# TensorE's order of work inside a step of the two attention stages, and a filler matmul for the second score pair

## The chip, the cores and the metric

The kernel runs on one core of one Trainium2 chip. The metric is the time on the device in microseconds (us), from the first to the last instruction of the core plus the little that lies around it. The engines are named as the profile names them: PE is TensorE's matmuls and PEld its weight loads, DVE is VectorE, ACT is ScalarE, POOL is GpSimd, SP is SyncE (here it only issues DMAs).

## The reference

Input `x` is `[8, 128, 32, 32]`: 8 images, 128 channels, 1024 positions. Six residual blocks follow one another. The change touches the first and the third:

```python
# block 1: strip-window attention, twice (shift 0 and 2), two halves of the channels each
attn = softmax(einsum('whqc,whkc->whqk', q * scale, k)); o = einsum('whqk,whkc->whqc', attn, v) + lepe
# block 3: full attention over the 1024 positions, 16 heads of 8 channels
attn = softmax(einsum('bhqd,bhkd->bhqk', q, k)); out = einsum('bhqk,bhkd->bhqd', attn, v)
return out @ w_proj + b_proj
```

The other blocks (a depthwise convolution with a squeeze-and-excite gate, a mixture of 8 GELU experts, a local attention over 33 neighbours, a mixture of 8 SiLU experts) are left alone.

## The kernel before

Each block is a stage of its own, with a barrier after it. Two stages have the form that matters here: `window_attention` (8 images of 16 steps, 128 steps) and `token_attention` (8 images of 64 steps, 512 steps). In both, the engines have programs of their own that meet only at semaphores, and every engine goes through its program strictly in order.

A step `n` of an image handles four heads, `j` = 0 to 3. Head `j` lives on partitions 32j to 32j+31, so its score matmul uses a quarter of TensorE's rows, and matmuls of different heads can run side by side. For a step TensorE does this work:

- **S(a)**, `scores(n, a)`: transposed scores of the pair a=0 (heads 0, 1) or a=1 (heads 2, 3) into `st_ps[:, a]`. There is one such PSUM buffer for each pair, so it waits on `st_free[a]` until ScalarE has taken the pair's scores of step n-1. Ahead of S(0) stands `fill_array`: a 128x128 identity times 512 columns, whose result the scores overwrite. It computes nothing that is used.
- **M(j)**, `ahead(j)`: the plain scores of a unit of work two ahead, for their row maximum. They go to one of the three slots of `mx_ps` in turn, so each waits on `mx_free` until VectorE has reduced the use three before.
- **T**, `turn`: in one step of eight (token stage) or of four (window stage) a small transpose of the maxima, which takes a slot of `mx_ps` too.
- **V(n-1)**, `values(i, n - 1)`: probabilities times values, float32, into the one buffer `o_ps`. It waits on both `st_free` semaphores, which say that both exponentials of step n-1 are done, and on `o_free`, which says that ScalarE has copied out what `o_ps` held.

ScalarE's program for step n (`image` under `@block.scalar`) is E(0), E(1), that is the exponentials of the pairs into `PT` (two buffers, by the parity of n), and then `take(n-1)`, which copies `o_ps` away. In the window stage every step has a `take`; in the token stage one step in eight has. VectorE reduces the four M in the order 2, 3, 0, 1, with the copy of T between.

TensorE's order in a step is written out by hand in `image`:

```python
for a, pair in enumerate(PAIRS):          # PAIRS = ((2, 3), (0, 1))
    pe.wait_ge(st_free[a], ...)
    scores(n, a)
    for j in pair:
        ahead(j)
    ... turn, for a == 0 ...
values(i, n - 1)
```

So it is: fill, S(0), M(2), M(3), [T], S(1), M(0), M(1), V(n-1). S(0) with M(2) and M(3) occupies all four row groups, and so does S(1) with M(0) and M(1). At step 3 of an image, five float32 matmuls (`warm_up`) stand ahead of S(0). The last image has no M in its last units.

Of the kernel before, what the change touches and what calls it, by code (L numbers as in the profile page):

```python
# [34 lines left out]
HALF = N // 2  # L35
# [330 lines left out]
def fill_array(nc, out, ident, rows):  # L366

    nc.tensor.matmul(out, ident[:], rows, start=True, stop=True)  # L368
# [8 lines left out]
def window_attention(chip, X, qk_scr, v_scr, d_scr, ident, identf):  # L377
# [10 lines left out]
    nc = chip.nc  # L388
    U, S, STEPS, TURN = 4, 2, 16, 1
# [25 lines left out]
    with chip.stage() as ctx:  # L415
        QK = chip.buf(ctx, "QK", [C, U, 2, S, N], F16)
        QS, KS = QK[:, :, 0], QK[:, :, 1]
# [13 lines left out]
        st_ps = chip.psum(ctx, "st_ps", [C, 2, 2, HALF])  # L431
# [16 lines left out]
        with nc.Block() as block:  # L448
# [84 lines left out]
            @block.tensor  # L533
            def _(pe):
                def rows(buf, u, s, j, count):
                    return buf[32 * j:32 * j + count, u, s]

                def max_scores(u, n, j, use):

                    for w in range(4):  # L540
                        at = slice((n % 2 * 4 + w) * C, (n % 2 * 4 + w + 1) * C)
                        mm = nc.tensor.matmul(mx_ps[:, use % 3, w * C:(w + 1) * C],  # L542
                                              rows(QS, u, n // 2 % 2, j, STACK)[:, at],
                                              rows(KS, u, n // 2 % 2, j, STACK)[:, at], start=True, stop=True)
                    mm.then_inc(mx_ready, 1)

                def turn(use):
                    nc.tensor.transpose(mx_ps[:, use % 3, 0:C // 2].bitcast(F16), mp[:].rearrange("p c n -> p (c n)"),
                                        ident[:]).then_inc(mx_ready, 1)

                def scores(n, a):
                    u, s = n // 4, n // 2 % 2
                    if a == 0:
                        fill_array(nc, st_ps[:, a, 1], ident, KS[:, u, s, 0:HALF])
                    for w in range(4):
                        at = slice((n % 2 * 4 + w) * C, (n % 2 * 4 + w + 1) * C)
                        for e in range(2):
                            mm = nc.tensor.matmul(st_ps[:, a, e, w * C:(w + 1) * C], rows(KS, u, s, 2 * a + e, ROWS)[:, at],  # L558
                                                  rows(QS, u, s, 2 * a + e, ROWS)[:, at], start=True, stop=True)
                    mm.then_inc(st_ready[a], 1)  # L560

                def values(i, n):
                    u, s = n // 4, n // 2 % 2
                    if n % 4 == 0:
                        pe.wait_ge(va_done, i * U + (u + 1))
                    for a in range(2):
                        pe.wait_ge(st_free[a], i * STEPS + (n + 2))
                    pe.wait_ge(o_free, i * STEPS + (n + 1))
                    for w in range(4):
                        for j in range(4):  # L570
                            mm = nc.tensor.matmul(o_ps[32 * j:32 * j + 32, w * C:(w + 1) * C],  # L571
                                                  VA[:, u % 2, n % 2 * 4 + w, 2 * j + s, :],
                                                  PT[:, n % 2, j, w * C:(w + 1) * C], start=True, stop=True)
                    mm.then_inc(pv_done, 1)

                use = 0
                for u in range(2):
                    pe.wait_ge(qk_loaded[u], 64)
                    for n in range(4):
                        for j in (2, 3, 0, 1):  # L580
                            pe.wait_ge(mx_free, use + 1)
                            max_scores(u, n, j, use)
                            use += 1
                        if use == 20:
                            pe.wait_ge(split, 3)
                            pe.wait_ge(mx_free, use + 1)
                            turn(use)
                            use += 1

                def image(i, kind):  # L590
                    for n in range(STEPS):
                        u = n // 4
                        with_max = kind != "last" or u < 2
                        if n % 4 == 0:
                            pe.wait_ge(rows_loaded[u % 2], i * 64 + (u // 2 * 32 + 32))
                            if with_max:
                                pe.wait_ge(qk_loaded[(u + 2) % 4], i * 64 + (64 if u < 2 else 128))
                        def ahead(j):
                            if with_max:
                                use = LEAD + MX[kind][n, j]  # L600
                                pe.wait_ge(mx_free, i * PER + (use + 1))
                                max_scores((u + 2) % 4, n, j, use)

                        for a, pair in enumerate(PAIRS):
                            pe.wait_ge(st_free[a], i * STEPS + (n + 1))
                            if n == WARM_AT and a == 0:
                                warm_up(nc, st_ps[:, a, 0], identf, X)
                            scores(n, a)
                            for j in pair:
                                ahead(j)  # L610
                            if a:
                                continue
                            if n % 4 == TURN and (kind != "last" or u < 3):
                                pe.wait_ge(split, i * 12 + (3 * u + 6))
                                for c in TURNS[u]:
                                    use = LEAD + MX[kind]["turn", u, c]
                                    pe.wait_ge(mx_free, i * PER + (use + 1))
                                    turn(use)
                        if n:
                            values(i, n - 1)  # L620
                        elif kind != "first":
                            values(i - 1, STEPS - 1)

                periods(pe, image)
                values(LAST, STEPS - 1)

# [149 lines left out]
def token_attention(chip, X, dram, qk_scr, v_scr, d_scr, ident, identf, bias):  # L776
# [10 lines left out]
    nc = chip.nc  # L787
    K, G, KT, TURN, PROJ = 4, 8, 8, 3, 24
    PAIRS = ((2, 3), (0, 1))
    STEPS = G * KT  # L790
# [18 lines left out]
    def st_use(n, a, kind):  # L809

        return n if a or kind == "first" else n - 1 + (n >= PROJ)

    def st_per(a):
        return STEPS if a else STEPS + 1

    with chip.stage() as ctx:
# [32 lines left out]
        with nc.Block() as block:  # L849
# [75 lines left out]
            def _(pe):  # L925
# [13 lines left out]

                def scores(n, a):  # L940
                    g, kt = n // KT, n % KT
                    if a == 0:
                        fill_array(nc, st_ps[:, a, 1], ident, KS[:, g // 2, 0:HALF])
                    for e in range(2):
                        mm = nc.tensor.matmul(st_ps[:, a, e], rows(KS, g // 2, 2 * a + e, ROWS)[:, kt * C:(kt + 1) * C],  # L945
                                              rows(QS, g // 2, 2 * a + e, ROWS)[:, g % 2 * HALF:(g % 2 + 1) * HALF],
                                              start=True, stop=True)
                    mm.then_inc(st_ready[a], 1)
# [38 lines left out]
                def image(i, kind):  # L987
                    for n in range(STEPS):
# [8 lines left out]
                        def ahead(j):  # L997
                            if with_max:
                                use = LEAD + MX[kind][n, j]
                                pe.wait_ge(mx_free, i * PER + (use + 1))  # L1000
                                max_scores((g + 2) % G, n, j, use)

                        for a, pair in enumerate(PAIRS):
                            pe.wait_ge(st_free[a], i * st_per(a) + (st_use(n, a, kind) + 1))
                            if n == WARM_AT and a == 0:
                                warm_up(nc, st_ps[:, a, 0], identf, X)
                            scores(n, a)
                            for j in pair:
                                ahead(j)
                            if a:  # L1010
                                continue
                            if n % KT == TURN and (kind != "last" or g < G - 1):
                                use = LEAD + MX[kind]["turn", g]
                                pe.wait_ge(split, i * 24 + (3 * g + 6))
                                pe.wait_ge(mx_free, i * PER + (use + 1))
                                turn(use)
                        if n:
                            values(i, n - 1, kind)
                        elif kind != "first":
                            values(i - 1, STEPS - 1, "mid")  # L1020

                periods(pe, image)
                values(LAST, STEPS - 1, "mid")
# [1210 lines left out]
```

## Time and profile before

| | |
|---|---|
| median of 3 runs | 4332.66 us (4330.0 to 4343.4) |
| the profiled execution | 4330.0 us; span 4328.1 us |
| mean granted TensorE clock | 0.918 of full speed |
| PE busy | 3475.9 us (80%) |
| DVE busy | 2491.5 us (58%) |
| ACT busy | 1932.5 us (45%) |
| POOL busy | 840.6 us (19%) |
| score matmuls, window / token stage | 2048 / 2048 |
| fill matmuls, window / token stage | 128 / 512 |

Busy times are sums over the whole program, which runs through stages with quite different limits. The two attention stages lie at 333 to 860 us and at 1215 to 2820 us of the span. In a timeline row the columns are start, duration, engine, line of the kernel, operation, tiles written and read, their shapes and count; the bracket at the end is the engine's idle time before the row and what ended it. A row with a count above one merges overlapping or adjoining instructions.

### The profile page before, as it was taken

How to read it: one execution, taken by the hardware profiler on the slowest of the kernel's cores; microseconds unless marked ns; L12 is line 12 of the kernel's file. 1: busy time of each engine (PE TensorE's matmuls, PEld its weight loads, DVE VectorE, ACT ScalarE, POOL GpSimd, SP SyncE). 2: the span in 40 equal slices, each digit the busy share in tenths (PEclk: the TensorE clock that was granted, in tenths of full speed). 3: DMA queues.
4: the chain of work that ended last, by engine and by line, in shares of the span. 5: the costliest groups of instructions: out<-in, count | busy, mean ns of one | idle time of the engine just before them, and what ended most of it. 6: DMA issues, size and time to landing. Idle time of an engine off the chain costs nothing. (4 is left out here: it accounts for less than half of the span.)

```text
span 4328.1 us, 73701 instructions
## 1 busy us (share of the span) xinstructions
PE 3475.9 (80%) x24603; PEld 1555.9 (36%) x24603; DVE 2491.5 (58%) x4085; ACT 1932.5 (45%) x2321; POOL 840.6 (19%) x861
## 2 busy tenths in 40 slices
PE   6988777747687877777777777778987839999999
PEld 4655454414311111111111111153366714444444
DVE  3237565555588787787878788533458423333333
ACT  1216565611146666666656666633432213232322
POOL 0001323310000000000000000004410015555555
PEclk9988787968789999999999999979998869999999
DMA  4543444300500000000000000004400032223221
GB/s 137 142 117 89 99 95 100 83 13 2 173 10 14 19 15 22 17 19 20 14 20 14 21 18 15 10 1 154 152 20 0 0 112 80 79 82 98 82 83 47
DMA packets 137576, 247.68 MB, mean 57 GB/s; under 512 B 34809, under 2 KB 47265, under 8 KB 136801
## 3 DMA queue, kind: packets, MB, share of 16 engines
q1 hardware_dynamic: 137312, 243.98, 19.6%
q8 instruction: 188, 3.08, 0.3%
q14 instruction: 76, 0.61, 0.0%
HBM read 171.55 MB, written 56.62 MB: 53 GB/s over the span
## 5 line engine op out<-in xcount | busy, mean ns | idle before, releaser
L1073 DVE TENSOR_REDUCE mxv<-mx_ps 128x1 f32<-128x512 f32 x2048 | 1279.8, 682 | 303.2 <-PE mx_ps L932 303.1
L1048 ACT ACTIVATE PT<-st_ps 128x1024 f32<-128x1024 f32 x1024 | 993.0, 1021 | 507.2 <-PE st_ps L945 505.2
L932 PE MATMUL mx_ps<-KS,QS 24*128 24x512 f16 x2048 | 543.3, 396 | 309.4 <-DVE mxv L1073 292.9
L959 PE MATMUL o_ps<-PT,VA 128*32 128x512 f32 x4096 | 555.1, 614 | 1.1 <-ACT PT L1048 0.9
L1916 DVE TENSOR_TENSOR u<-h_ps,s 128x512 f32<-128x512 f32 x352 | 243.4, 691 | 541.1 <-ACT s L1891 493.8
L1953 POOL TENSOR_TENSOR hg<-u,gb 128x512 f32<-128x512 f32 x352 | 451.4, 1284 | 378.7 <-DVE u L1916 301.0
L1891 ACT ACTIVATE s<-h_ps 128x512 f32<-128x512 f32 x352 | 210.1, 597 | 595.3 <-PE h_ps L1865 595.3
L667 DVE TENSOR_REDUCE mxv<-mx_ps 128x4 f32<-128x512 f32 x512 | 319.9, 683 | 191.9 <-PE mx_ps L542 191.5
L1873 PE MATMUL y_ps<-hg,w 128*128 128x512 f32 x704 | 360.7, 596 | 55.2 <-POOL hg L1953 55.1
L945 PE MATMUL st_ps<-QS,KS 26*128 26x512 f16 x2048 | 332.8, 388 | 10.9 <-issue 9.9
L932 PEld LDWEIGHTS mx_ps<-KS,QS 24*128 24x128 f16 x2048 | 137.4, 91 | 561.0 <-DVE mxv L1073 525.5
L643 ACT ACTIVATE PT<-st_ps 128x1024 f32<-128x1024 f32 x256 | 249.2, 1024 | 123.1 <-PE st_ps L558 116.8
L1863 PE MATMUL h_ps<-xh,wh 128*128 128x512 f16 x704 | 268.7, 382 | 32.8 <-DVE xl L1909 32.0
L1864 PE MATMUL h_ps<-xl,wh 128*128 128x512 f16 x704 | 268.6, 382 | 0.0
L1865 PE MATMUL h_ps<-xs,wl 128*128 128x512 f16 x704 | 268.3, 381 | 0.0
L363 POOL TENSOR_TENSOR mt<-nm,less 128x16 f32<-128x16 f32 x64 | 13.8, 216 | 1301.0 <-DVE nm L1078 1300.8
L542 PE MATMUL mx_ps<-QK 24*128 24x128 f16 x2048 | 163.5, 245 | 76.9 <-DVE mxv L667 58.5
L368 PE MATMUL st_ps<-KS,ident 128*128 128x512 f16 x512 | 202.1, 395 | 23.4 <-issue 13.8
L368 PEld LDWEIGHTS st_ps<-KS,ident 128*128 128x128 f16 x512 | 49.0, 96 | 454.6 <-issue 426.1
L363 POOL TENSOR_TENSOR VA<-VS,unit 128x512 f32<-128x512 f32 (+1 forms) x64 | 52.8, 825 | 698.3 <-DMA VS<-v 605.4
L1873 PEld LDWEIGHTS y_ps<-hg,w 128*128 128x128 f32 x704 | 132.2, 191 | 117.4 <-issue 51.0
L571 PE MATMUL o_ps<-PT,VA 128*32 128x128 f32 x4096 | 162.3, 307 | 2.4 <-ACT OR L636 2.3
(231 smaller groups left out, 4242.6 us busy)
## 6 DMA issues: line engine op xcount, KB each, us to landing
gb<-g SPq DMA_DIRECT2D x64, 512.0 KB, 3.7
gb<-g SPq DMA_DIRECT2D x16, 2048.0 KB
QK<-qk SPq DMA_DIRECT2D x128, 192.0 KB
qk<-hl SPq DMA_DIRECT2D x80, 256.0 KB, 3.3
RB<-d SPq DMA_DIRECT2D x48, 256.0 KB, 3.4
qk<-hl SPq DMA_DIRECT2D x64, 128.0 KB, 3.2
v<-vs SPq DMA_DIRECT2D x32, 256.0 KB, 3.2
VS<-v SPq DMA_DIRECT2D x32, 256.0 KB, 2.9
```

What stands on the lines that cost most here:

```text
L368: nc.tensor.matmul(out, ident[:], rows, start=True, stop=True)
L667: nc.vector.tensor_reduce(mxv[:, u % 2, j, n // 2 % 2, at:at + 4], mx_ps[:, slot].rearrange("p (w k) -> p w k", w=4), AX.X, ALU.max).then_ ...
L932: nc.tensor.matmul(mx_ps[:, use % 3, :], rows(QS, g // 2, j, STACK)[:, t * C:(t + 1) * C], rows(KS, g // 2, j, STACK)[:, half * HALF:(half ...
L945: mm = nc.tensor.matmul(st_ps[:, a, e], rows(KS, g // 2, 2 * a + e, ROWS)[:, kt * C:(kt + 1) * C], rows(QS, g // 2, 2 * a + e, ROWS)[:, g ...
L959: mm = nc.tensor.matmul(o_ps[32 * j:32 * j + 32, :], VA[:, g // 2 % 2, kt, j, :], PT[:, n % 2, j, :], start=(kt == 0), stop=(kt == KT - 1))
L1048: nc.scalar.activation(PT[:, n % 2, 2 * a:2 * a + 2], st_ps[:, a], ACT.Exp, scale=1.0 / SHIFT ** 2).then_inc(st_free[a], 1)
L1073: nc.vector.tensor_reduce(mxv[:, g % 2, j, t, half:half + 1], mx_ps[:, slot], AX.X, ALU.max).then_inc(mx_free, 1)
L1863: nc.tensor.matmul(out, wh[:, m, c, :], xh[:, s], start=True, stop=False)
L1864: nc.tensor.matmul(out, wh[:, m, c, :], xl[:, s], start=False, stop=False)
L1865: mm = nc.tensor.matmul(out, wl[:, m, c, :], xs[:, s], start=False, stop=True)
L1873: nc.tensor.matmul(y_ps[:, s], w2[:, c, :], hg[:, m % HG_SLOTS], start=(c == 0), stop=(c == CHUNKS - 1)).then_inc(y_steps, 1)
L1953: nc.gpsimd.tensor_tensor(hg[:, n % HG_SLOTS], u[:, n % H_SLOTS], gb[:, s, tile], ALU.mult).then_inc(gated, 1)
```

## The change

Both stages get the same edit in `scores` and in TensorE's `image`. The fill matmul is now issued ahead of S(1) too. M of the pair's first head moves ahead of the wait for `st_free` and of the scores. And `values` moves from the end of the step into the pass for a=0, ahead of S(1). The new order is M(2), fill, S(0), M(3), [T], V(n-1), M(0), fill, S(1), M(1). The programs of the other engines and the numbering of the slots are as before.

```diff
                 def scores(n, a):
-                    if a == 0:
-                        fill_array(nc, st_ps[:, a, 1], ident, ...)
+                    fill_array(nc, st_ps[:, a, 1], ident, ...)
...
                         for a, pair in enumerate(PAIRS):
+                            ahead(pair[0])
                             pe.wait_ge(st_free[a], ...)
                             if n == WARM_AT and a == 0:
                                 warm_up(nc, st_ps[:, a, 0], identf, X)
                             scores(n, a)
-                            for j in pair:
-                                ahead(j)
+                            ahead(pair[1])
                             if a:
                                 continue
                             if n % KT == TURN and ...:
                                 ...
                                 turn(use)
-                        if n:
-                            values(i, n - 1, kind)
-                        elif kind != "first":
-                            values(i - 1, STEPS - 1, "mid")
+                            if n:
+                                values(i, n - 1, kind)
+                            elif kind != "first":
+                                values(i - 1, STEPS - 1, "mid")
```

## Rows read from the trace of the kernel before

**Rows 1.** Busy PE, PEld, DVE, ACT, POOL, then clock, DMA: window stage, token stage.
```profile
333.00:860.00 527.00, 406.62 (x8286) 261.53 (x8289) 318.56 (x535) 322.65 (x384) 161.12 (x187) 0.83 0.42 93
1215.00:2820.00 1605.00, 1263.11 (x8816) 308.33 (x8815) 1253.42 (x2121) 1038.03 (x1096) 94.37 (x235) 0.98 0.06 17
```

**Rows 2.** The page's costliest groups: token stage's exponentials (busy, mean ns, idle before).
```profile
L1048 ACT ACTIVATE PT<-st_ps 128x1024 f32<-128x1024 f32 x1024 | 993.0, 1021 | 507.2 <-PE st_ps L945 505.2
```

**Rows 3.** Timeline of one step of the token stage, PE, ACT and DVE.
```profile
1602.10 0.39 PE L368 MATMUL st_ps<-KS,ident 128*128 128x512 f16 x1
...
1602.42 0.39 PE L945 MATMUL st_ps<-QS,KS 26*128 26x512 f16 x2
...
1602.43 0.60 PE L932 MATMUL mx_ps<-KS,QS 24*128 24x512 f16 x3
...
1602.66 0.38 PE L945 MATMUL st_ps<-QS,KS 26*128 26x512 f16 x2
1602.85 1.94 ACT L1048 ACTIVATE PT<-st_ps 128x1024 f32<-128x1024 f32 x2 [0.91 <-PE st_ps L945]
1602.89 2.48 DVE L1073 TENSOR_REDUCE mxv<-mx_ps 128x1 f32<-128x512 f32 x4 [0.36 <-PE mx_ps L932]
...
1603.64 0.39 PE L932 MATMUL mx_ps<-KS,QS 24*128 24x512 f16 x1 [0.60 <-DVE mxv L1073]
...
1603.95 1.06 PE L959 MATMUL o_ps<-PT,VA 128*32 128x512 f32 x8
...
1604.95 0.39 PE L368 MATMUL st_ps<-KS,ident 128*128 128x512 f16 x1
```

**Rows 4.** Timeline, token stage: fill matmuls at both ends of eight steps.
```profile
1573.02 0.39 PE L368 MATMUL st_ps<-KS,ident 128*128 128x512 f16 x1
...
1596.40 0.39 PE L368 MATMUL st_ps<-KS,ident 128*128 128x512 f16 x1
```

**Rows 5.** Timeline, token stage: the last exponentials and the last V.
```profile
2799.19 1.94 ACT L1048 ACTIVATE PT<-st_ps 128x1024 f32<-128x1024 f32 x2 [0.23 <-PE st_ps L945]
...
2801.28 1.06 PE L959 MATMUL o_ps<-PT,VA 128*32 128x512 f32 x8 [0.87 <-ACT PT L1048]
```

**Rows 6.** Timeline of one step of the window stage.
```profile
562.11 0.39 PE L368 MATMUL st_ps<-QK,ident 128*128 128x512 f16 x1
...
562.43 0.23 PE L558 MATMUL st_ps<-QK 26*128 26x128 f16 x2
...
562.93 1.94 ACT L643 ACTIVATE PT<-st_ps 128x1024 f32<-128x1024 f32 x2
...
563.68 0.39 PE L542 MATMUL mx_ps<-QK 24*128 24x128 f16 x4 [0.57 <-DVE mxv L667]
...
564.00 1.08 PE L571 MATMUL o_ps<-PT,VA 128*32 128x128 f32 x32
565.02 0.10 PEld L368 LDWEIGHTS st_ps<-QK,ident 128*128 128x128 f16 x1 [0.21 <-issue]
```

**Rows 7.** Timeline, end of the window stage, steps without M.
```profile
844.55 2.01 ACT L643 ACTIVATE PT<-st_ps 128x1024 f32<-128x1024 f32 x2
...
846.37 0.67 ACT L636 COPY OR<-o_ps 128x512 f32<-128x512 f32 x1
...
847.19 1.08 PE L571 MATMUL o_ps<-PT,VA 128*32 128x128 f32 x32 [0.17 <-ACT OR L636]
```

**Rows 8.** Timeline, window stage: SP's rows DMA, the stall, low-clock steps, image boundary.
```profile
500.61 1.22 SPq L461 DMA_DIRECT2D QK<-mT  x2
...
510.41 0.60 PE L368 MATMUL st_ps<-QK,ident 128*128 128x512 f16 x1 [5.40 <-DMA QK<-mT]
...
519.92 0.61 PE L368 MATMUL st_ps<-QK,ident 128*128 128x512 f16 x1
...
524.32 0.61 PE L368 MATMUL st_ps<-QK,ident 128*128 128x512 f16 x1
...
531.08 0.61 PE L368 MATMUL st_ps<-QK,ident 128*128 128x512 f16 x1 [3.36 <-issue]
```

More of the change, by code:

```diff
@@ L552, in scores @@
                     u, s = n // 4, n // 2 % 2
-                    if a == 0:
-                        fill_array(nc, st_ps[:, a, 1], ident, KS[:, u, s, 0:HALF])
+                    fill_array(nc, st_ps[:, a, 1], ident, KS[:, u, s, 0:HALF])
                     for w in range(4):
@@ L618, in image @@
                                     turn(use)
-                        if n:
-                            values(i, n - 1)
-                        elif kind != "first":
-                            values(i - 1, STEPS - 1)
+                            if n:
+                                values(i, n - 1)
+                            elif kind != "first":
+                                values(i - 1, STEPS - 1)
                 periods(pe, image)
@@ L941, in scores @@
                     g, kt = n // KT, n % KT
-                    if a == 0:
-                        fill_array(nc, st_ps[:, a, 1], ident, KS[:, g // 2, 0:HALF])
+                    fill_array(nc, st_ps[:, a, 1], ident, KS[:, g // 2, 0:HALF])
                     for e in range(2):
@@ L1003, in image @@
                         for a, pair in enumerate(PAIRS):
+                            ahead(pair[0])
                             pe.wait_ge(st_free[a], i * st_per(a) + (st_use(n, a, kind) + 1))
@@ L1007, in image @@
                             scores(n, a)
-                            for j in pair:
-                                ahead(j)
+                            ahead(pair[1])
                             if a:
@@ L1016, in image @@
                                 turn(use)
-                        if n:
-                            values(i, n - 1, kind)
-                        elif kind != "first":
-                            values(i - 1, STEPS - 1, "mid")
+                            if n:
+                                values(i, n - 1, kind)
+                            elif kind != "first":
+                                values(i - 1, STEPS - 1, "mid")
                 periods(pe, image)
```

## The prediction

> **What bounds the kernel now.** I read the busy time by stretch first. The token stage takes 1605 us for 512 steps and the window stage 527 us for 128; both hold part of their span in which no engine is full, since PE, DVE and ACT are busy 79%, 78% and 65% of the token stage [rows 1]. So a step is set by a loop of waits between engines, not by one engine's work, and the timeline of one step is the view to read.
>
> The step in [rows 3] runs from fill to fill, 1602.10 to 1604.95, 2.85 us. The fill starts at 1602.10. S(0), M(2), M(3) start together at 1602.42, S(1) and M(0) a wave later at 1602.66, because they use row groups that the first wave holds. M(1) is the fourth M of the step and there are three slots, so it waits for VectorE's first reduction and starts at 1603.64; PE stood idle for 0.60 us, and the bracket names DVE. V follows at 1603.95 and the next fill at 1604.95. The loop is therefore 0.32 (fill to scores) + 0.47 (M(2) to its reduction at 1602.89) + 0.75 (to M(1)) + 0.31 (M(1) to V) + 1.00 (V to fill) = 2.85. ScalarE is not in it: the two exponentials of this step start at 1602.85 and are over at 1604.79, and V(n), which needs them, only comes behind the whole next step's S and M, about 2 us later. ScalarE idles 0.91 us in each step [rows 3], 505 us over the stage, for PE's scores [rows 2].
>
> Eight steps with one T take 23.38 us [rows 4]: seven times 2.85 and one of 3.43, so T costs 0.58.
>
> The window stage has the same loop at 2.91 us [rows 6]. It also has a stall of 5.40 us before step 12 of an image, where the split maxima come back by DMA too late, and 3.36 us at the image boundary, after each of which the fill takes 0.61 instead of 0.39 us and a step 4.40 instead of 2.91 [rows 6, 8]: TensorE is then at the lower of its two clock levels, 1.2 GHz. The stage's mean clock is 0.83, the token stage's 0.98 [rows 1]. The stall stands in six of the eight images; one is shown.
>
> **What the change removes.** With M(2) ahead of the fill and V between M(3) and M(0), VectorE's first reduction is long done when M(1) comes. The 0.60 us of waiting goes. So does T's 0.58, as T now stands in front of V, which will be seen to wait.
>
> **What it adds.** V(n-1) moves ahead of S(1) of step n. V(n-1) needs the exponential of the second pair of step n-1, called E(1). S(1) of step n needs the same one. Before, S(1) went as soon as E(1) was over and V came later; now V, M(0) and a fill lie between E(1) of one step and S(1) of the next. That is a closed loop: S(1), E(1), V, M(0), fill, S(1). There is only one score buffer per pair, so nothing breaks it. Its pieces in the token stage:
>
> - S(1) to the start of E(1): 0.43, from scores at 1602.42 and exponential at 1602.85 [rows 3].
> - E(1): 1.02 [rows 2].
> - end of E(1) to V: 2799.19 + 1.94 = 2801.13, V at 2801.28, so 0.15 [rows 5].
> - V to the next PE instruction: 1.00 [rows 3].
> - M(0) alone to the fill: no row shows a row-tiled matmul followed by one over the full array. The nearest is M(1) to V, 0.31. Bounds: 0.24, the spacing of the two waves (1602.42 to 1602.66), and 0.42, that plus twice what M(1) to V has on top of a wave. I take 0.31, the same kind of transition. Below nothing is excluded, as PE issues in order.
> - fill to scores: 0.32 [rows 3].
>
> Sum 3.23 us, 0.38 above 2.85. Does anything else take longer? PE's own work between S(1) and V is one wave 0.24, M(2) 0.31, fill 0.32, S(0) with M(3) 0.31: 1.18 against 0.43 + 1.02 + 0.15 = 1.60 in the loop. So M(2), the first fill, S(0), M(3) and even T (about 0.2 more) are free, hidden behind E(1), with 0.42 to spare. If that cover were gone they would cost 1.18 - 0.24. VectorE needs 2.48 for four reductions [rows 3], less than 3.23, and the slots come back in time: M(0) wants the reduction of the step before's M(1), over some 1.2 us after S(1), while M(0) comes at 2.6.
>
> Two waves of row tiles follow each other at 0.24, while scores behind a full-array fill of the same 512 columns come at 0.32 [rows 3]. The Trainium skill (TensorEngine Tiling, Key Properties) says that changing the tiling mode drains TensorE; this order has six changes between full array, row tiles and column tiles in a step where there were three. By that rule, the trace agrees, the loop is 3.23; were such changes free, with M(0) and the fill at 0.24 each, it would be 3.08.
>
> Token stage, from [rows 2 to 5]:
> - 512 x 0.38 = +195.
> - T no longer shows: 63 x 0.58 = -37.
> - once in eight steps ScalarE copies `o_ps` behind E(1), and the next V waits for that copy, as it is in-order behind E(1) and V needs the buffer. In [rows 7] the second exponential starts at 844.55 + 2.01 - 1.02 = 845.54, the copy at 846.37 and V at 847.19, so 1.65 from E(1) to V in place of 1.17: 63 x 0.48 = +30.
> - The warm-up and the image boundary fall in the same slack of 0.42: 15 x -0.42 = -6.
> - 16 steps of the last image have no M; ScalarE alone set them, two exponentials in 1.94 [rows 5], about 2.1. They become 3.23 - 0.31 = 2.92. Above the 0.38 already counted: +8.
> Together +190.
>
> Window stage. Here every step has the copy, so the loop is 0.50 (scores 562.43 to exponential 562.93 [rows 6]) + 0.83 (E(1) to copy) + 0.67 (copy) + 0.15 (to V) [rows 7] + 1.02 (V to fill [rows 6]) + 0.32 (M(0), from M(1) to V, 563.68 to 564.00) + 0.32 (fill to scores) = 3.81, against 2.91. The 120 steps with M: 90 x 0.90 + 30 with T at 0.90 - 0.58, +91. The last 8 without M, about 2.4 by the pieces of [rows 7] and 3.5 after: +9. Against it: the rows DMA is issued at 500.61, in the step behind T's, and the fill that waits for it starts at 510.41, 9.8 us later [rows 8]; three steps of 3.81 are 11.4 where three of 2.91 were 8.7, so the stall of 5.40 goes (six times, -32), and with it the drop of the clock for the four steps behind it, 1.49 each [rows 6, 8], if nothing else lowers it: 6 x 4 x 1.49 = -36. Boundaries and warm-ups fall in PE's slack, about -10. Together +22.
>
> At the lower clock V, M(0) and fills take twice as long on PE and ScalarE's pieces don't; I count the same difference there. The second fill as such costs only what it adds to the loop, its 0.32, since the first one left it. SP's and POOL's programs are not touched; every DMA is issued at the same point of the same program, and they gain time.
>
> Sum: 4330 + 190 + 22 = 4542 on the profiled execution's own time. The median of the runs lies 2.7 above it: 4545.
>
> **The rivals.**
>
> *The wait for E(1) is covered anyway.* This is the one on the other side. If E(1) is over when PE has done M(2), fill, S(0), M(3), PE's own work decides: 1.18 + 1.00 + 0.31 + 0.32 = 2.81 a step. Token: 512 x -0.04 = -20, T falls from 0.58 to its 0.2, -24. Window: -0.1 x 128 = -13, T -11, stall and clock -68. Time about 4200. It decides from the point where S(1) to V is under 1.18, that is E(1) ready 0.42 sooner than [rows 2, 3, 5] say; nothing in the trace hints at that.
>
> *A shorter loop.* If the release to V is as short as that from VectorE to M(1) (a reduction takes about 0.65, four of them 2.48, so 1603.54 to 1603.64, 0.10) and M(0) and the fill cost a wave each: 0.43 + 1.02 + 0.10 + 1.00 + 0.24 + 0.24 = 3.03. Then token 92 - 37 + 30 - 6 + 8 = +87, window 22 - 128 x 0.21 = -5, 4415 beside the runs' median.
>
> *Dearer switches.* Three more changes of mode at 0.1 above the rows' price, two of them in the loop, give 3.43 and 4.01: 640 x 0.20 = +128, 4673. For it: no row has this order. Against it: the two transitions that are shown cost 0.1.
>
> *The window stage stays slow.* If the stall stays, or the boundary keeps the clock down through more of the image, -68 falls away: 4613. For it: a step of 3.8 with the same useful work keeps the array less busy. Against it: the second fill.
>
> *Gain and loss cancel,* within 0.3% (which is about what a measurement can tell from no change): token's +0.38 would have to be +0.02. Only between the first two rivals.
>
> **How the numbers follow.** Forecast 0.60, wait covered 0.05, shorter loop 0.12, dearer switches 0.10, window slow 0.10, cancel 0.03. Predicted 4545. The range runs from near the shorter loop to near the dearer switches, 4430 to 4650. Faster 0.05, same 0.03, slower 0.92.
>
> **What would show it.** In the token stage the distance from S(1) of one step to the next should be near 3.23, with PE idle 0.3 to 0.5 us right before V, and the bracket of V naming ACT, where M(1)'s bracket named DVE. The steps with T should be as long as the others. V behind a copy should name `OR`. In the window stage V should name ACT `OR` in every step, at about 3.8. The fill before step 12 should have no wait for the DMA. The prediction is wrong if V shows no idle time before it, if the step is under 2.9, or if the fills at 0.39 turn to 0.61 through the token stage.

## The result

The changed kernel takes 4556.75 us (median of 4 runs, 4534.22 to 4561.75) against 4332.26 us: ratio 1.0503, 95% interval 1.0462 to 1.0543. The profiled execution took 4556.71 us with a span of 4554.6, which is 226.5 more than the span before. The forecast was 4545, 212 above the 4332.66 it started from (190 for the token stage, 22 for the window stage).

The two stages account for it. The first fence has the exponentials of the changed kernel, grouped by tile (count, minimum, median and maximum in ns, first and last start in us). The second has waits of its token stage (us in total, times, the longest). The third has the wait of M(1) in the token stage of the kernel before.

```profile
L1046 ACT ACTIVATE PT<-st_ps x1024: 1017/1023/1044, 1274.8 to 3025.5; 128x1024 f32<-128x1024 f32 x171
L642 ACT ACTIVATE PT<-st_ps x256: 1018/1024/1046, 337.5 to 920.6; 128x1024 f32<-128x1024 f32 x128
```

```profile
ACT PT L1046 <- PE st_ps L943: 710.5, 538, 6.6
...
PEld o_ps L957 <- ACT PT L1046: 212.7, 367, 1.1
...
PE o_ps L957 <- ACT PT L1046: 107.9, 368, 1.2
```

```profile
PE mx_ps L932 <- DVE mxv L1073: 291.9, 553, 1.0
```

From first to last exponential the token stage takes 1750.7 us where it took 1582.4 (+168.3), and the window stage 583.1 where it took 522.8 (+60.3). The two sum to 228.6; everything else is 2 us shorter. The wait of M(1) for VectorE, 291.9 us before, is down to 1.0 us, and in its place stands V, which waits for ScalarE's `PT`. ScalarE's own idle time before its exponentials went up from 505 [rows 2] to 710 us, though its work is the same. A lower clock is not what made the kernel slower: the mean granted clock of the token stage is 0.97 (before 0.98), that of the window stage 0.85 (before 0.83).

The timeline of one token step of the changed kernel, from the looped middle images (PE, ACT and DVE):

```profile
1651.90 0.39 PE L943 MATMUL st_ps<-QS,KS 26*128 26x512 f16 x2
...
1652.33 1.94 ACT L1046 ACTIVATE PT<-st_ps 128x1024 f32<-128x1024 f32 x2 [1.21 <-PE st_ps L943]
...
1652.43 0.39 PE L368 MATMUL st_ps<-KS,ident 128*128 128x512 f16 x1
...
1652.75 0.39 PE L943 MATMUL st_ps<-QS,KS 26*128 26x512 f16 x2
...
1653.40 1.06 PE L957 MATMUL o_ps<-PT,VA 128*32 128x512 f32 x8 [0.26 <-ACT PT L1046]
...
1654.40 0.38 PE L931 MATMUL mx_ps<-KS,QS 24*128 24x512 f16 x1
...
1654.72 0.39 PE L368 MATMUL st_ps<-KS,ident 128*128 128x512 f16 x1
1654.82 2.57 DVE L1071 TENSOR_REDUCE mxv<-mx_ps 128x1 f32<-128x512 f32 x4 [0.48 <-PE mx_ps L931]
...
1655.04 0.39 PE L943 MATMUL st_ps<-QS,KS 26*128 26x512 f16 x2
```

S(1) starts at 1651.90 and the next S(1) at 1655.04: 3.14 us, against 2.85 [rows 3]. Between them lie 0.43 to E(1), 1.02 for it, 0.05 from its end to V at 1653.40 (the release of V), 1.00 to M(0), 0.32 to the fill and 0.32 to S(1). M(2), the first fill, S(0) and M(3) all lie between S(1) and V, and PE still idles 0.26 us there by the bracket. (The two exponentials that the ACT row merges are E(1) of one step and E(0) of the next.)

In the first and the last image, whose code is not in a loop, the release from E(1) to V is slower, and the step is 3.23:

```profile
1399.58 1.94 ACT L1046 ACTIVATE PT<-st_ps 128x1024 f32<-128x1024 f32 x2 [1.30 <-PE st_ps L943]
...
1400.75 1.07 PE L957 MATMUL o_ps<-PT,VA 128*32 128x512 f32 x8 [0.35 <-ACT PT L1046]
...
1403.98 1.06 PE L957 MATMUL o_ps<-PT,VA 128*32 128x512 f32 x8 [0.35 <-ACT PT L1046]
```

E(1) ends at 1399.58 + 1.02 = 1400.60 and V starts at 1400.75, 0.15 later, as in [rows 5].

A token step with ScalarE's copy, and two steps of the window stage:

```profile
1657.10 1.06 PE L957 MATMUL o_ps<-PT,VA 128*32 128x512 f32 x8 [0.81 <-ACT OR L1030]
```

```profile
514.71 1.08 PE L570 MATMUL o_ps<-PT,VA 128*32 128x128 f32 x32 [0.61 <-ACT OR L635]
...
518.45 1.08 PE L570 MATMUL o_ps<-PT,VA 128*32 128x128 f32 x32 [0.79 <-ACT OR L635]
```

V in the token step comes 3.70 us behind the V before it (1653.40), and it names the copy. In the window stage each V names the copy, and the steps are 3.74 us apart, with T (514.71) as without. The rows around step 12 of an image and the image boundary, answering to [rows 8]:

```profile
523.53 0.39 PE L368 MATMUL st_ps<-QK,ident 128*128 128x512 f16 x1
...
525.47 0.39 PE L542 MATMUL mx_ps<-QK 24*128 24x128 f16 x4 [1.20 <-DMA QK<-mT]
525.79 0.39 PE L368 MATMUL st_ps<-QK,ident 128*128 128x512 f16 x1
...
527.96 0.61 PE L368 MATMUL st_ps<-QK,ident 128*128 128x512 f16 x1
...
547.13 0.60 PE L542 MATMUL mx_ps<-QK 24*128 24x128 f16 x4 [5.14 <-issue]
547.66 0.61 PE L368 MATMUL st_ps<-QK,ident 128*128 128x512 f16 x1
```

The stall for the rows DMA is down from 5.40 to 1.20 us here. Over all images there were six such stalls before, 34.7 us together; there are four now, 8.1 us together, the longest 2.97. The fills still go to 0.61 us, the lower clock level, within that step (525.79 to 527.96). The idle time at this image boundary is 5.14 where it was 3.36; it is the longest of the five boundaries that have one, which sum to 20.9 us where they summed to 17.0. Into and out of the looped images (from the first image, and to the last) there is no such idle time in either kernel.

### The profile page after: what moved, and what is told of

Its sections match the earlier page's. It is cut to its first block and busy times, and to the rows that moved or that the text cites. A ratio compares the mean times of both kernels' runs of the same rounds, so it can differ in the third digit from the quotient of the medians.

```text
span 4554.6 us, 74651 instructions
## 1 busy us (share of the span) xinstructions
PE 3870.5 (85%) x25243; PEld 1648.1 (36%) x25243; DVE 2549.4 (56%) x4085; ACT 1923.6 (42%) x2321; POOL 840.2 (18%) x861
## 5 line engine op out<-in xcount | busy, mean ns | idle before, releaser
L1071 DVE TENSOR_REDUCE mxv<-mx_ps 128x1 f32<-128x512 f32 x2048 | 1315.2, 685 | 413.8 <-PE mx_ps L931 413.5
L1046 ACT ACTIVATE PT<-st_ps 128x1024 f32<-128x1024 f32 x1024 | 1003.6, 1022 | 710.7 <-PE st_ps L943 710.5
L931 PE MATMUL mx_ps<-KS,QS 24*128 24x512 f16 x2048 | 731.7, 397 | 30.3 <-DMA QS<-qk 16.4
L666 DVE TENSOR_REDUCE mxv<-mx_ps 128x4 f32<-128x512 f32 x512 | 332.9, 685 | 231.8 <-PE mx_ps L542 229.5
L368 PE MATMUL st_ps<-KS,ident 128*128 128x512 f16 x1024 | 406.0, 396 | 6.8 <-ACT TX L1036 6.2
L943 PE MATMUL st_ps<-QS,KS 26*128 26x512 f16 x2048 | 404.4, 392 | 0.0
L642 ACT ACTIVATE PT<-st_ps 128x1024 f32<-128x1024 f32 x256 | 263.9, 1031 | 270.8 <-PE st_ps L557 269.8
L542 PE MATMUL mx_ps<-QK 24*128 24x128 f16 x2048 | 206.8, 240 | 48.5 <-issue 20.9
L368 PEld LDWEIGHTS st_ps<-KS,ident 128*128 128x128 f16 x1024 | 97.7, 95 | 353.8 <-issue 344.1
L957 PEld LDWEIGHTS o_ps<-PT,VA 128*32 128x32 f32 x4096 | 85.0, 108 | 298.5 <-ACT PT L1046 212.7
L943 PEld LDWEIGHTS st_ps<-QS,KS 26*128 26x128 f16 x2048 | 96.0, 91 | 242.7 <-issue 242.7
```

The source lines that it names most:

```text
L666: nc.vector.tensor_reduce(mxv[:, u % 2, j, n // 2 % 2, at:at + 4], mx_ps[:, slot].rearrange("p (w k) -> p w k", w=4), AX.X, ALU.max).then_ ...
L931: nc.tensor.matmul(mx_ps[:, use % 3, :], rows(QS, g // 2, j, STACK)[:, t * C:(t + 1) * C], rows(KS, g // 2, j, STACK)[:, half * HALF:(half ...
L957: mm = nc.tensor.matmul(o_ps[32 * j:32 * j + 32, :], VA[:, g // 2 % 2, kt, j, :], PT[:, n % 2, j, :], start=(kt == 0), stop=(kt == KT - 1))
L1046: nc.scalar.activation(PT[:, n % 2, 2 * a:2 * a + 2], st_ps[:, a], ACT.Exp, scale=1.0 / SHIFT ** 2).then_inc(st_free[a], 1)
L1071: nc.vector.tensor_reduce(mxv[:, g % 2, j, t, half:half + 1], mx_ps[:, slot], AX.X, ALU.max).then_inc(mx_free, 1)
```

## The experiments

The change has three parts: the second fill, M ahead of the scores, V ahead of S(1). E1 to E3 add each alone, and E4 takes V out of the whole. All edits are in both stages unless it is said otherwise. Stage lengths are of the profiled execution, from the first to the last start of the exponentials, as above. Each ratio is to runs of the kernel before that were made beside that kernel's; their medians lie between 4332 and 4341 us.

| kernel | median us | ratio to before (95%) | window stage | token stage |
|---|---|---|---|---|
| before | 4332.26 | | 522.8 | 1582.4 |
| changed | 4556.75 | 1.0503 (1.0462 to 1.0543) | 583.1 | 1750.7 |
| E1 second fill alone | 4325.04 | 0.9965 (0.9947 to 0.9983) | 515.7 | 1578.0 |
| E2 V ahead alone | 4192.3 | 0.9661 (0.9628 to 0.9693) | 510.7 | 1454.4 |
| E3 M ahead alone | 4168.63 | 0.9614 (0.9582 to 0.9646) | 516.0 | 1419.2 |
| E4 changed, V back at the end | 4453.05 | 1.0269 (1.0235 to 1.0303) | 580.0 | 1644.5 |
| E5 changed, one fill | 4218.15 | 0.972 (0.9687 to 0.9753) | 525.2 | 1464.0 |
| E6 before, no fill | 4788.55 | 1.1023 (1.0987 to 1.1059) | 537.3 | 2022.8 |
| E7 changed, copy between | 4509.68 | 1.0392 (1.0367 to 1.0416) | 558.3 | 1721.8 |
| E8 E2 with copy between | 4135.96 | 0.9533 (0.9509 to 0.9557) | 479.9 | 1430.5 |
| E9 E3 token, E8 window | 4123.36 | 0.9521 (0.9501 to 0.954) | 477.7 | 1418.8 |
| E10 E4 with second warm-up | 4418.53 | 1.0208 (1.0181 to 1.0235) | 579.4 | 1610.9 |

**E1, the second fill alone.**

```diff
-                    if a == 0:
-                        fill_array(nc, st_ps[:, a, 1], ident, ...)
+                    fill_array(nc, st_ps[:, a, 1], ident, ...)
```

> The order of before, with the second fill ahead of S(1) in both stages; nothing else. Theory (the loop of waits decides): M(1) still waits for VectorE's first reduction, 1.22 us after S(0), and the second fill with the change to row tiles, 0.63 us, lies inside that wait. Token step 2.85 us as before, window step 2.91, total within 15 us of before; the idle time of 0.60 ahead of M(1) shrinks to about 0.3. Rival (the second fill and its changes of tiling mode are what made the changed kernel slower): 0.32 us or more in each of 640 steps, 200 us slower or more.

It came out 0.35% faster. Its token step:

```profile
1650.54 0.39 PE L368 MATMUL st_ps<-KS,ident 128*128 128x512 f16 x1
...
1651.19 0.39 PE L368 MATMUL st_ps<-KS,ident 128*128 128x512 f16 x1
...
1652.08 0.39 PE L931 MATMUL mx_ps<-KS,QS 24*128 24x512 f16 x1 [0.17 <-DVE mxv L1071]
1652.39 1.07 PE L957 MATMUL o_ps<-PT,VA 128*32 128x512 f32 x8
1653.39 0.10 PEld L368 LDWEIGHTS st_ps<-KS,ident 128*128 128x128 f16 x1 [0.84 <-issue]
```

From 1650.54 to 1653.39 it is 2.85 us as before. M(1) waits 0.17 where it waited 0.60 [rows 3], so the fill lies inside the wait and cost nothing. One more full-array matmul in each of 640 steps is by itself not what slows the changed kernel.

**E2, V ahead alone.**

```diff
                             scores(n, a)
                             for j in pair:
                                 ahead(j)
                             if a:
                                 continue
                             ... turn ...
+                            ... values(i, n - 1) ...
-                        ... values(i, n - 1) ...
```

> Only V moves ahead of S(1), one fill, no M ahead of the scores. Theory: the loop through E(1) loses M(0) and the fill, token stage 0.43 + 1.02 + 0.05 + 1.00 = 2.50 us, so VectorE's four reductions (2.5 to 2.6) decide instead, step about 2.57 and no extra for T, but 0.48 in each step with a copy: about -135 us in the token stage. Window stage 0.50 + 0.83 + 0.67 + 0.05 + 1.02 = 3.07 us against 2.91, 0 to +30 us. Total about 4210. Rival (moving V ahead of S(1) is by itself what costs): slower than before by 100 us or more.

4192, 3.4% faster, where 4210 was expected. The token stage lost 128 us of the expected 135, and the step runs at 2.52 (V at 1652.11 and 1654.63):

```profile
1649.72 7.06 DVE L1073 TENSOR_REDUCE mxv<-mx_ps 128x1 f32<-128x512 f32 x11
...
1652.11 1.07 PE L959 MATMUL o_ps<-PT,VA 128*32 128x512 f32 x8
...
1653.10 0.39 PE L945 MATMUL st_ps<-QS,KS 26*128 26x512 f16 x2
...
1654.63 1.06 PE L959 MATMUL o_ps<-PT,VA 128*32 128x512 f32 x8
```

S(1) comes at 1653.10, 0.99 behind V, with nothing between, and V has no idle time before it. VectorE's reductions follow one another without a gap (eleven in 7.06), so VectorE sets the step, as expected. The window stage, expected at 0 to +30, was 12 us shorter, so that part of the expectation missed. The rival falls: moving V ahead of S(1) does not cost by itself in this order.

**E3, M ahead alone.**

```diff
                         for a, pair in enumerate(PAIRS):
+                            ahead(pair[0])
                             pe.wait_ge(st_free[a], ...)
                             scores(n, a)
-                            for j in pair:
-                                ahead(j)
+                            ahead(pair[1])
```

> Only M(2) ahead of S(0) and M(0) ahead of S(1), one fill, V at the end of the step. Theory: VectorE's first reduction is over before M(1) comes, PE's own work is M(2) 0.31, fill 0.32, two waves 0.24 each, M(1) 0.31, V 1.00 = 2.42 us, no loop through E(1); VectorE decides at 2.5 to 2.6 a step in both stages. Token -170, window -35 us, total about 4125. Rival (the order of M is neutral, the slots of mx_ps hold it up at another place): 2.85 us a step, no change.

3.9% faster, 4169 against an expected 4125. The token stage gained 163 us of the expected 170, the window stage 7 of 35. VectorE is now the bound: eleven reductions run into one another.

```profile
1649.81 6.85 DVE L1073 TENSOR_REDUCE mxv<-mx_ps 128x1 f32<-128x512 f32 x11
```

The step is 2.48 us. In the window stage most of the gain is missing: the seven steps that hold the stall for the rows DMA take 68 us together where they took 58, as the shorter steps leave the DMA less time to hide in, and 40 of 128 fills are at 0.6 us where it was 36.

**E4, the changed kernel with V back at the end.**

```diff
-                            ... values(i, n - 1) ...
+                        ... values(i, n - 1) ...
```

> The changed kernel with V back at the end of the step: two fills, M(2) and M(0) ahead. Theory (V ahead of S(1) with M(0) and a fill behind it is what costs): the loop through E(1) is gone, PE's own work decides: M(2) 0.31, fill 0.32, S(0) with M(3) 0.24, M(0) 0.31, fill 0.32, wave 0.31, V 1.00 = 2.81 us. Token -45, window -15 us against before, total about 4270, which is 285 below the changed kernel. Rival (second fill and mode changes are the cost): stays above 4480.

Taking V out of the loop gave back 104 us, 4453, and not the 285 that I expected. The step itself is as worked out where the clock is full: V starts at 1650.37, 1653.18 and 1655.99, 2.81 us apart.

```profile
1650.37 1.07 PE L957 MATMUL o_ps<-PT,VA 128*32 128x512 f32 x8
...
1653.18 1.06 PE L957 MATMUL o_ps<-PT,VA 128*32 128x512 f32 x8
...
1655.99 1.06 PE L957 MATMUL o_ps<-PT,VA 128*32 128x512 f32 x8
```

Of the miss, 107 us lie in the token stage and 72 us in the window stage. In the token stage most of it is one slow stretch. These are the busy times of the stage and of that stretch (columns as in [rows 1]; the granted clock is the third number from the end), then the fills around the point where the clock fell:

```profile
1273.00:2921.00 1648.00, 1630.51 (x9314) 368.75 (x9313) 1296.54 (x2118) 1047.82 (x1095) 92.57 (x234) 0.91 0.06 16
2145.00:2362.00 217.00, 216.36 (x776) 33.92 (x775) 113.93 (x179) 89.14 (x90) 7.40 (x19) 0.51 0.03 8
```

```profile
2141.28 0.39 PE L368 MATMUL st_ps<-KS,ident 128*128 128x512 f16 x1 [0.89 <-ACT TX L1036]
...
2142.13 0.39 PE L368 MATMUL st_ps<-KS,ident 128*128 128x512 f16 x1
...
2144.96 0.61 PE L368 MATMUL st_ps<-KS,ident 128*128 128x512 f16 x1
...
2149.94 0.61 PE L368 MATMUL st_ps<-KS,ident 128*128 128x512 f16 x1
...
2151.44 0.61 PE L368 MATMUL st_ps<-KS,ident 128*128 128x512 f16 x1
...
2154.92 0.61 PE L368 MATMUL st_ps<-KS,ident 128*128 128x512 f16 x1
```

From 2145 to 2362 us TensorE was at 1.2 GHz while it was busy 216.36 of 217 us, and a step took 4.98 us (2149.94 to 2154.92). It had fallen after the output projection of step 24, and it did not come back until the next image's warm-up matmuls. This happened in one image, which took 283 us where the others took 192 to 200. The window stage, too, stayed as long as the changed kernel's: 91 of its 256 fills are at the lower level, against 52 in the changed kernel.

**E10, E4 with a second warm-up.**

```diff
-                            if n == WARM_AT and a == 0:
+                            if n in (WARM_AT, PROJ + 2) and a == 0:
```

(token stage only)

> E4 (two fills, M ahead, V at the end) missed its 4270 by 183 us; its trace shows one token image of 283 us at 1.2 GHz with TensorE busy throughout, 4.98 us a step. Here a second group of five warm-up matmuls stands at step 26 of each token image. Theory: the clock fell at the projection step and does not come back by the step's own matmuls, but does after full-array float32 matmuls; the long image goes from 283 to about 200 us, seven further groups cost 4.3 us each, so about 4400 to 4410 and no token image over 215 us. Rival (the slow image comes from something else): an image near 285 us remains, total 4480.

4418.53, the slow image is gone (no image takes over 208 us; the one that took 283 takes 205), and the token stage is 34 us shorter in spite of the extra matmuls. That image, nearly whole, now has:

```profile
2093.00:2300.00 207.00, 203.54 (x1193) 48.49 (x1190) 167.73 (x274) 130.87 (x138) 12.27 (x30) 0.95 0.07 18
```

The clock still falls behind the projection in two other images. There the second warm-up (L374) is followed by fills at the upper level:

```profile
2581.74 0.61 PE L368 MATMUL st_ps<-KS,ident 128*128 128x512 f16 x1
...
2586.72 6.27 PE L374 MATMUL st_ps<-X,identf 128*128 128x512 f32 x10
2592.83 0.38 PE L368 MATMUL st_ps<-KS,ident 128*128 128x512 f16 x1
```

So the slow image was the clock, and the clock came back behind full-array float32 matmuls where it had not behind the steps' own. The kernel ended 9 us above the expected 4400 to 4410, as the other images grew by some 4 to 10 us each. What keeps the window stage of E4 long was read from its fills and not tested: it is as long in E10 (579.4 us).

**E5, the changed kernel with one fill.**

```diff
+                    if a == 0:
+                        fill_array(nc, st_ps[:, a, 1], ident, ...)
-                    fill_array(nc, st_ps[:, a, 1], ident, ...)
```

> The changed kernel without the second fill: M(2), fill, S(0), M(3), [T], V(n-1), M(0), S(1), M(1). The second fill cost nothing when it was added alone (E1). Theory: it costs 0.63 us a step here, since behind V it stands in the loop (M(0) has to be done before the full array, 0.31, then 0.32 to the scores), while M(0) and S(1) as row tiles go together. Loop 0.43 + 1.02 + 0.05 + 1.00 + 0.02 = 2.52, VectorE 2.5 to 2.6: token step about 2.55, window step about 3.1, total about 4185. Rival (the fill costs its own 0.32 wherever it stands): about 2.82 in the token stage, 4350.

4218, 339 us below the changed kernel and 2.8% below before. The fill that was free in E1 is worth 287 us of the token stage here, 0.56 us a step on average and 0.60 in a full-clock step of the looped images (3.14 against 2.54). Expected was 4185; the token stage is within 10 us of E2's, and the window stage took 525 instead of E2's 511. The rows show M(0) and S(1) starting together at the end of V:

```profile
1671.31 1.06 PE L959 MATMUL o_ps<-PT,VA 128*32 128x512 f32 x8
...
1672.31 0.39 PE L932 MATMUL mx_ps<-KS,QS 24*128 24x512 f16 x1
1672.31 0.39 PE L945 MATMUL st_ps<-QS,KS 26*128 26x512 f16 x2
```

In the changed kernel S(1) starts 0.64 behind M(0) (1654.40 to 1655.04).

**E6, before with no fill.**

```diff
-                    if a == 0:
-                        fill_array(nc, st_ps[:, a, 1], ident, ...)
```

> The kernel before with no fill matmul at all. Leaves out only matmuls whose result is overwritten. Question: what is the fill for, and what would the clock do? Theory: at the full clock the loop loses its 0.32, step 2.53 us in both stages, but with row and column tiles alone the granted clock falls to 1.2 GHz for long stretches after each idle stretch; with the low-clock step near 4 us the kernel ends above before, 4400 to 4900. Rival (the fill does nothing for the clock): 640 x 0.32 = 205 us faster, about 4130.

4788.55, 10.2% slower. The token stage by busy times, and one step:

```profile
1232.00:3256.00 2024.00, 1818.63 (x8285) 270.12 (x8284) 1254.17 (x2117) 1031.56 (x1095) 92.73 (x234) 0.54 0.05 13
```

```profile
1640.25 0.61 PE L941 MATMUL st_ps<-QS,KS 26*128 26x512 f16 x2
...
1642.22 1.94 PE L955 MATMUL o_ps<-PT,VA 128*32 128x512 f32 x8
...
1644.09 0.61 PE L941 MATMUL st_ps<-QS,KS 26*128 26x512 f16 x2
```

Mean clock 0.54, step 3.84 us. The one fill of before, 0.32 us in its loop, buys the upper clock level for this stage.

**E7, the changed kernel with ScalarE's copy between the exponentials.**

```diff
                         for a in range(2):
                             act.wait_ge(st_ready[a], ...)
                             nc.scalar.activation(PT[...], st_ps[:, a], ACT.Exp, ...)
+                            if a:
+                                continue
+                            ... take(i, n - 1) ...
-                        ... take(i, n - 1) ...
```

> The changed kernel with ScalarE's copy of o_ps moved between the two exponentials, in both stages. Theory: V waits for the copy only because it stands behind E(1) in ScalarE's order; between them it falls in ScalarE's idle time. Window loop 0.50 + 1.02 + 0.05 + 1.02 + 0.32 + 0.32 = 3.23 instead of 3.74 us, and the token stage's steps with a copy 3.14 instead of 3.70: about -55 us and -30 us, total 4470 against 4557. Rival (the copy is not in the loop): no change.

4509.68, 47 us faster than the changed kernel. The token stage lost 29 us, as worked out, and 3.70 us steps are gone. The window stage gained 25 of 55; 66 of its 256 fills are at the lower level against 52. So the copy was in the loop in both stages. In the window stage part of the gain went back: the seven steps that hold the stall for the rows DMA take 46 us together where they took 37, and more fills are at the lower clock level.

**E8, V ahead alone, with the copy between.** E2 with E7's edit.

> Only V ahead of S(1) (as E2) and ScalarE's copy between the exponentials. Theory: with the copy out of the loop the window step falls from 3.1 to about 2.6 us at the full clock, and the token steps with a copy from 3.1 to 2.55. Against E2 (4192) -35 to -50 us in the window stage, less where the clock is low, and -30 us in the token stage: about 4120. Rival (VectorE and PE decide there already): as E2.

4135.96, 56 us below E2: 31 in the window stage (35 to 50 expected), 24 in the token stage (30 expected). The rival, no gain over E2, falls.

**E9, M ahead in the token stage, E8's order in the window stage.**

> Token stage as in E3 (M ahead, one fill, V at the end), window stage as in E8 (V ahead of S(1), copy between the exponentials). Theory: the stages are independent, so their lengths add: token 1420 us as in E3, window 481 as in E8, which is 43 + 163 below before: total about 4125, 10 below E8. Rival (the stages disturb each other through the clock or the DMAs): over 4140.

4123.36, 4.8% below before and the fastest kernel here. The stage lengths are those of E3 and E8 within 3 us, so the stages did not disturb each other.

## Why the prediction held, and where it did not

**The bound of before.** The loop through M(2), VectorE and M(1) is confirmed from both sides: E1 fills its wait for nothing, E3 shortens it by reordering the same matmuls and gains 163 us in the token stage.

**The new loop S(1), E(1), V, M(0), fill, S(1).** Right, with every piece but one: 0.43, 1.02, 1.00 and the last 0.32 stand in the rows as they stood in the sum, and M(0) to the fill is 0.32 where the sum had 0.31. V names ScalarE, and M(2), fill, S(0), M(3) and T lie free behind E(1). The idle time before V is 0.26 in the looped images, just under the 0.3 to 0.5 that I had given as a sign, and 0.35 in the others. The experiments say which of the loop's members cost: V alone in it (E2, E5) makes a step shorter than before; M(0) and the fill behind V, 0.64 together, make it longer. The same two fills and the same early M without V in the loop (E4) take 2.81 at the full clock, again less than before.

**The release from E(1) to V.** This term was mis-sized. I took 0.15 from [rows 5], which are of the last image, in code without a loop. There it holds. In the six looped images of the changed kernel it is 0.05, so the step is 3.14 and not 3.23, and 384 steps came out 0.09 shorter, 35 us. Why the two differ, no run shows. The range had the short release in it, as half of the second rival. M(0) to the fill, which no row showed, was 0.31 to 0.32, the middle of its bounds, and the third rival (dearer switches) is refuted with it.

**T and the copy.** T vanished as forecast: V of a T step comes at the common distance. The copy costs 0.56 a time where I had 0.48, and E7 gives 29 us back for 63 of them.

**Token stage together.** Forecast +190, measured +168. The short release is -35, the other terms came out some 13 us dearer; among other things 35 of 1024 fills are at the lower clock level, where 12 of 512 were.

**Window stage.** Forecast +22, measured +60, and this step failed. The loop was right (3.81 forecast, 3.74 measured; S(1) to E(1) is 0.44 where I had 0.50). The table sums the time from one E(1) to the next, over all images, read from the starts of the exponentials, and sets the terms of the forecast beside it. Steps are counted from 0 within an image; the last column sums to 20 and not 22 by rounding and because 119 of the 120 steps with M lie in it.

| window stage, us | before | changed | difference | forecast |
|---|---|---|---|---|
| ordinary steps with M (3 to 10) | 184.9 | 226.6 | +42 | +45 |
| stall and the steps behind it (11 to 14) | 145.6 | 125.7 | -20 | -47 |
| boundary to warm-up (15, 0, 1, 2) | 171.3 | 202.6 | +31 | +13 |
| last 8 steps, without M | 20.2 | 27.3 | +7 | +9 |

Two terms failed. The first is the credit for the stall and the clock, 68 us, of which 41 came. The stalls gave back 27 of their 32 us, so most of what is missing is the clock's 36: the clock still falls behind the shorter stall, and the term was too large from the start, as it counted four steps at the lower level behind each stall, where four of the six images had three. The sign that no fill or M before step 12 waits for the DMA did not come true either (1.20 us in the row). The second is the slack at the boundaries and warm-ups, credited with 10 us: these steps grew by 1.0 us each, no less than the others, their steps at the lower level cost 5.2 us, and the idle time there rose by 4 us in total. The *window stage stays slow* rival had this mechanism at +68; about half of it happened. The window stage's error of +38 and the token stage's of -22 partly cancel and leave 4557 against 4545, so part of that closeness is luck.

**The rival on the other side** (E(1) is covered anyway) is excluded by the idle time ahead of each V. Its figure of 2.81 us for PE's own work was right, though, and E4 shows it at the full clock; E4 also shows that a stage in which PE's own work decides need not keep that clock. What lowers the clock in the last steps of a window image stays open.

## What to carry to other kernels

When a matmul is moved ahead of another in an in-order queue, write down the closed loop through the other engine and see whether the move puts work between the release and the next request; here a filler inside an existing wait was free (E1), and the same filler behind the release cost 0.60 us a step (E5), as M(0) has to be done before it. Take the latency of a release from the part of the program in which most of the steps run. A consumer that waits for a copy only because it is queued behind an exponential is cured on the other engine, by reordering two instructions.

## What the runs showed of the hardware

With only row-tiled and column-tiled matmuls in its steps (E6) the granted clock was 0.54 over the token stage at 90% busy PE (1818.63 of 2024 us); with one full-array matmul of 512 columns a step it was 0.98 [rows 1]. In E4, with two such matmuls a step, TensorE ran 217 us at 1.2 GHz while it was 99.7% busy, and the fills were back at 0.38 us only behind the full-array float32 warm-up. The Trainium skill (TensorE: Matmul & The Clock Gate, Why this matters for your kernels) advises to keep TensorE busy continuously for the most matmul throughput. The stretch in E4 does not bear that out, since it was busy throughout at the lower level, and the measurement decides.

In the token stage of the changed kernel the release from ScalarE to a waiting matmul took 0.05 us in looped code and 0.15 in straight code with otherwise the same instructions (1653.35 to 1653.40, and 1400.60 to 1400.75). This is not a rule for all looped code: in the window stage of E7, V started 0.11 us behind the end of E(1) in straight code (372.42 to 372.53) and 0.10 in looped code (501.93 to 502.03).
